# A two-layer attention and expert kernel: slot reads in fours, normalisation two steps later, clears and ranks in another order

### Which function is being tuned?

```python
x = x + tanh(g_xattn[0]) * L0_xattn(layernorm(x), ctx, ...)   # softmax
x = x + tanh(g_ffn[0])   * L0_ffn(layernorm(x), ...)          # top 2 of 8 experts, 128 -> 512 -> 128, gelu
x = x + tanh(g_xattn[1]) * L1_xattn(layernorm(x), ctx, ..., pos_q, pos_k, mask)
                           # biased by -slope * (pos_q - pos_k), e / (1 + sum e)
x = x + tanh(g_ffn[1])   * L1_ffn(layernorm(x), ...)

def ffn(x):                       # both layers in this form
    probs = softmax(x @ w_router)
    topk_w, topk_idx = top_k(probs, 2)
    h = gelu(x @ w1[e] + b1[e]);  y = h @ w2[e] + b2[e]   # for the two e of each row
    return sum(y * topk_w)
```

### What was edited?

SyncE reads up to four offsets of a row of `soff` in one call. It asks for the weights of slots 0 to 3 before it waits for the scattered rows, then for the rows of slots 0 to 3, weights 4 and 5, rows 4 to 7, and from then on for weights of slot s - 2 and rows of slot s. GpSimd finishes the norm of unit u + 1 before it scatters unit u, from unit 1 on. ScalarE converts the query positions in steps 1 and 2 in place of 5 and 6, clears `xd` in steps 3 to 9 in place of 0 to 6, and applies a unit's norm two steps later. After the last step the turns, statistics and ranks of the last units stand in another order, on TensorE and VectorE. The experts' first product stands after two transposes in place of three.

```diff
 def slot_loads(l):
-    for s in range(SLOTS):
-        e = sp.value_load(soff[0:1, 1, s:s + 1], min_val=0, max_val=(E - 1) * SW)
+    held = {}
+    def offset(row, s, top):
+        if s % 4 == 0:
+            n = min(4, SLOTS - s)
+            held[row] = nc.values_load_multi_w_load_instructions(
+                soff[0:1, row, s:s + n], engines=[mybir.EngineType.SP], min_val=0, max_val=top)[1]
+        return held[row][s % 4]
+    def load_weights(s):
+        e = offset(1, s, (E - 1) * SW)
         if s >= WRING:
             sp.wait_ge(sem(f"y_ready{l}"), s - WRING + 1)
         sp.dma_start(WS[:, s % WRING, :], w1b[l][:, bass.ds(e, SW)]).then_inc(sem(f"ws_in{s % WRING}"), 16)
-        if s == 0:
-            sp.wait_ge(sem(f"xd_in{l}"), 16 * PAIRS)
-        r = sp.value_load(soff[0:1, 2, s:s + 1], min_val=0, max_val=E * REGION + (E - 1) * P)
+    def load_rows(s):
+        r = offset(2, s, E * REGION + (E - 1) * P)
         ...
         sp.dma_start(XS[:, s % RING, :], xd[bass.ds(r, P), :]).then_inc(sem(f"xs_in{s % RING}"), 16)
+    for s in range(4):
+        load_weights(s)
+    sp.wait_ge(sem(f"xd_in{l}"), 16 * PAIRS)
+    for s in range(4):
+        load_rows(s)
+    for s in range(4, WRING):
+        load_weights(s)
+    for s in range(4, RING):
+        load_rows(s)
+    for s in range(RING, SLOTS):
+        load_weights(s - RING + WRING)
+        load_rows(s)
+    for s in range(SLOTS - RING + WRING, SLOTS):
+        load_weights(s)
 def dispatch(l):
-    for u in range(NU):
-        if u < NU - 2:
-            finish_xm(l, u)
-        if u == NU - 3:
-            finish_xm(l, u + 1)
-        scatter_rows(l, u)
+    finish_xm(l, 0)
+    scatter_rows(l, 0)
+    finish_xm(l, 1)
+    for u in range(1, NU - 1):
+        if u + 1 < NU - 1:
+            finish_xm(l, u + 1)
+        scatter_rows(l, u)
+    scatter_rows(l, NU - 1)
 # ScalarE, attention step t
-    if l == 0 and t == 5:                      # posf
+    if l == 0 and t == 1:
-    if l == 0 and t == 6:                      # posh
+    if l == 0 and t == 2:
-    if l == 0 and ZPART * t < ZROWS:
-        clear_rows(t)
+    if l == 0 and 3 <= t < 3 + ZPARTS:
+        clear_rows(t - 3)
-        if t == route_step(u) + 1 and u < NU - 3:
+        if t == route_step(u) + 3:
             apply(l, u)
 # ScalarE, routing after the last step
-    for u in range(NU - 2, NU):
-        raw_copy(l, u)
-        if u == NU - 2:
-            apply(l, NU - 3)
+    apply(l, NU - 3)
+    raw_copy(l, NU - 2)
+    raw_copy(l, NU - 1)
 # TensorE, after the last step
+    raw_turn(l, NU - 2)
     out_product(l, NT - 2)
     place(l, NU - 3)
-    raw_turn(l, NU - 2)
+    logits(l, NU - 2)
     out_product(l, NT - 1)
-    logits(l, NU - 2)
 # TensorE, start of the experts
-    for s in range(3):
-        x_turn(s)
-    for s in range(2):
-        up(s)
+    x_turn(0)
+    x_turn(1)
+    up(0)
+    x_turn(2)
+    up(1)
 # VectorE, after the last step
     divide(l, NT - 2)
+    norm_xm(l, NU - 2)
     choose(l, NU - 3)
     divide(l, NT - 1)
     residual(l, NT - 2)
-    norm_xm(l, NU - 2)
     rank(l, NU - 3)
     residual(l, NT - 1)
     choose(l, NU - 2)
-    norm_xm(l, NU - 1)
+    link(measured(l, NU - 1))      # the statistics alone
+    choose(l, NU - 1)
     rank(l, NU - 2)
-    choose(l, NU - 1)
+    own_scale(l, NU - 1)           # the Newton steps and the scale
     rank(l, NU - 1)
```

More of the change, by code:

```diff
@@ L1192, in residual, with measured, norm_xm, own_scale @@
                                          in1=X[:, t, :], op0=ALU.mult, op1=ALU.add).then_inc(sem(f"resid{l}"), 1)
-            def norm_xm(l, u):
+            def measured(l, u):
                 t0, n = UNITS[u]
                 dve.wait_ge(sem(f"resid{l}"), t0 + n)
[L1198 to L1206, removed]
+                return statistics(t0, n)
+            def norm_xm(l, u):
+                measured(l, u).then_inc(sem("guess_ready"), 1)
+            def own_scale(l, u):
+                t0, n = UNITS[u]
+                newton(dve, link, t0, n)
+                dve.scalar_tensor_tensor(out=rstd[:, 2, t0:t0 + n], in0=mv[:, t0:t0 + n, 0], scalar=-1.0,
+                                         in1=rstd[:, 0, t0:t0 + n], op0=ALU.mult, op1=ALU.mult)\
+                   .then_inc(sem("scale_own"), 1)
             def choose(l, u):
```

### What did one profiled run look like?

One profiled execution on the slowest core, in us unless ns is written; L12 is line 12 of the kernel. 1 busy time (PEld: TensorE's weight loads), 2 busy tenths in 40 slices (PEclk: granted clock), 3 DMA queues, 4 the chain that ended last, 5 costly groups with the idle time before them and its releaser, 6 DMA issues.

```text
span 569.2 us, 12375 instructions
## 1 busy us (share of the span) xinstructions
PE 377.7 (66%) x3800; PEld 315.7 (55%) x3800; DVE 353.6 (62%) x1135; ACT 213.5 (38%) x399; POOL 238.1 (42%) x371
## 2 busy tenths in 40 slices
PE   4684871885720878898617898988371198878850
PEld 3263651664610768888505676766251097778850
DVE  3972871895482476666469868989348055555645
ACT  2673853462421222222143645664332022222213
POOL 3498085536464234444404602154357223344340
PEclk9986995997865899999957979999675589999995
DMA  6464750306003656776280203130001356666618
GB/s 194 46 196 148 245 167 1 90 21 210 20 24 91 179 161 192 198 203 195 59 294 3 58 10 67 40 75 25 14 20 57 105 161 192 187 180 183 193 42 222
DMA packets 61903, 67.84 MB, mean 119 GB/s; under 512 B 19387, under 2 KB 41936, under 8 KB 61552
## 3 DMA queue, kind: packets, MB, share of 16 engines
q1 hardware_dynamic: 52320, 48.82, 32.8%
q10 hardware_dynamic: 4976, 9.80, 4.9%
q0 software_dynamic: 4544, 8.44, 4.2%
HBM read 42.44 MB, written 19.37 MB: 109 GB/s over the span
## 4 chain that ended last, share of the span: by engine, by line
PE 21%; SPq 17%; DVE 17%; DMA 14%; issue 13%; POOL 12%; ACT 5%; POOLq 0%; ACTq 0%; DVEq 0%
DMA arenaA<-xd 9%; POOL xd L508 6%; PE PS L874 5%; PE PS L891 4%; SPq L404 4%; PE PS L1062 4%; SPq L401 3%; SPq L371 3%; SPq L398 3%; SPq L408 3%; DVE arenaB L1180 2%; DVE arenaB L1174 2%; DVE arenaB L1373 2%; DVE mx L1166 2%; DMA qaug<-arenaA 1%
## 5 line engine op out<-in xcount | busy, mean ns | idle before, releaser
L579 POOL DMA_INDIRECT yd<-arenaB,sidx x78 | 77.2, 989 | 136.3 <-DVE arenaB L1388 130.4
L754 ACT ACTIVATE arenaB<-arenaB 128x512 f32<-128x512 f32 x78 | 49.1, 630 | 163.9 <-DVE arenaB L1373 163.9
L508 POOL DMA_INDIRECT xd<-XR,dest x64 | 62.7, 980 | 77.3 <-DVE dest L1236 48.9
L874 PE MATMUL PS<-cst,arenaB 128*103 128x128 f32 x384 | 65.2, 313 | 36.0 <-ACT arenaB L696 30.7
L1062 PE MATMUL PS<-arenaB,arenaA 128*128 128x128 f32 x624 | 86.3, 284 | 1.1 <-DVE arenaB L1366 1.1
L1373 DVE TENSOR_TENSOR arenaB<-PS,arenaA 128x512 f32<-128x512 f32 x78 | 53.9, 691 | 49.1 <-PE PS L1062 49.0
L1072 PE MATMUL PS<-W,arenaB 128*128 x624 | 83.3, 277 | 0.2
L718 ACT ACTIVATE arenaA<-PS 103x384 f32<-103x384 f32 x128 | 57.2, 488 | 61.1 <-PE PS L874 56.1
L1062 PEld LDWEIGHTS PS<-arenaB,arenaA 128*128 128x128 f32 x624 | 79.4, 200 | 1.4 <-DVE arenaB L1366 1.4
L874 PEld LDWEIGHTS PS<-cst,arenaB 128*103 128x103 f32 x384 | 52.9, 194 | 46.5 <-ACT arenaB L696 32.7
L1072 PEld LDWEIGHTS PS<-W,arenaB 128*128 128x128 f32 x624 | 75.8, 192 | 0.7 <-issue 0.5
(11 more groups left out here) (143 smaller groups left out, 559.6 us busy)
## 6 DMA issues: line engine op xcount, KB each, us to landing
arenaA<-in_w1b SPq DMA_DIRECT2D x78, 322.0 KB, 3.2
xd<-maskw ACTq DMA_DIRECT2D x6, 1290.0 KB, 6.3
arenaA<-xd SPq DMA_DIRECT2D x78, 64.5 KB, 2.7
qaug<-arenaA SPq DMA_DIRECT2D x72, 64.0 KB
W<-in_w SPq DMA_DIRECT2D x2, 2048.0 KB, 9.3
arenaA<-yd SPq DMA_DIRECT2D x16, 256.0 KB, 4.6
yd<-arenaB,sidx POOLq DMA_INDIRECT x78
xd<-maskw ACTq DMA_DIRECT2D x1, 1032.0 KB, 5.5
```

Source lines behind the costliest of these rows:

```text
L508: pool.indirect_dma_start(xd, bass.IndirectOffsetOnAxis(ap=dest[:, t, k:k + 1], axis=0), XR[:, t, k, :], None).then_inc(sem(f"xd_in{l}"), 16)
L579: pool.indirect_dma_start(yd[l], bass.IndirectOffsetOnAxis(ap=sidx[:, s:s + 1], axis=0), Yb[:, s % 4, :], None, bounds_check=TOPK * B * Q - 1,
L754: act.activation(ge[:, s % 4, :], hb[:, s % 2, :], ACT.Gelu_apprx_tanh)\
L874: last = pe.transpose(bank(4 + m % 2)[0:CH, P * c:P * c + P], Pr[:, t % 2, g, CH * c:CH * c + CH], ident)
```

### How fast was the old version?

| what | before |
|---|---|
| median of 3 runs | 565.41 us |
| the profiled execution's own time | 571.0 us |
| its span | 569.2 us |
| TensorE matmul busy | 377.7 us (66%) |
| VectorE busy | 353.6 us (62%) |
| GpSimd busy | 238.1 us (42%) |
| ScalarE busy | 213.5 us (38%) |
| mean granted TensorE clock | 0.853 |
| layer 0 experts, first wait for rows to last product | about 185 to 281 us |
| layer 1 experts, the same | about 452 to 550 us |

### What was predicted before the run?

It took GpSimd's queue to bound attention and SyncE's queue the experts. The terms, 9 + 10 + 19 + 4 = 42 us off 565.4 us, gave about 523 us, range 506 to 542 us.

### What happened to the run time?

The edit saved 6.7% of the run time.

The changed kernel takes 526.45 us (median of 4 runs, 525.61 to 531.75), the kernel before in the same session 567.81 us (4 runs, 561.83 to 572.03). The ratio is 0.9329, 95% interval 0.9232 to 0.9427: faster by 6.7%. The profiled execution is the 531.75 us run, with a span of 529.9 us and a mean clock of 0.834 against 0.853 before, so the traces show a little less gain than the medians.

A forecast was written before the change was run, and what follows sets the result against it.

The forecast's parts named there:

- forecast 19 us: Experts of both layers together: slots at TensorE's pace and an earlier first product were to save 19 us.
- In the experts SyncE is at its limit: Experts: SyncE's queue, at 2.24 us from one slot's weights to the next, was taken to set the pace.
- 2.15 us were forecast: Experts: with reads in fours and rows two slots further ahead, TensorE sets the pace at about 2.15 us a slot.
- in place of 6 us: Experts: 0.16 us less on each of 39 slots was to save 6 us a layer.
- 3.5 us were forecast: Start of the experts: four weights asked for before and one turn less were to save 3.5 us a layer.
- The 9 us: Layer 0's attention: earlier positions and a later `apply` were to give back 9 us of 12.3 us idle.
- The 5 us: Unit 2's norm, ahead of the scatters and with `apply` later, was to save 5 of 6.7 us in each layer.
- the 2 us for unit 4's earlier norm: End of attention: unit 4's earlier norm starts the last scatters sooner, an estimated 2 us a layer.
- forecast 7 us: Layer 1's attention: 5 us for unit 2's norm wait and 2 us for unit 4's earlier norm.
- The way to the other side: Late clears and weights' transfers leave only the first 9 us, ending at 556 us; within 2% was given 0.05.

### Why was the prediction right, and where it was not?

The change made the kernel faster by 6.7%, 567.81 to 526.45 us, where 523 us were forecast in a range of 506 to 542 us. The largest part comes from the order in which SyncE asks for rows and weights: with these requests and the new start of the experts alone, attention and routing as before, the kernel took 547.78 us (ratio 0.9653), and both expert stages fell from 105.6 and 107.8 us to 96.0 and 95.8 us. The rest is attention, 10.2 us in layer 0 and 6.4 us in layer 1. The total was nearer the mark than its terms: the experts gave more than was forecast and layer 0's attention less, and that the two nearly cancel is luck.

**The experts: forecast 19 us, measured 23 us in the two traces, for a reason only half right.** The step that failed was "In the experts SyncE is at its limit", read from 2.24 us between one slot's weights and the next, with reads in fours as the first means against it. With every offset read by itself again and the new order kept, SyncE still took 2.24 us a slot, and the stages took 96.1 and 97.3 us. The queue's rate was not what had to go; it was the waits on top of it, and what the rows were tied to. Before, the rows of slot s were asked for behind the weights of slot s, and these behind the buffer that slot s - 6 frees, so SyncE stood 10.8 us for VectorE, with a queue that needs 2.20 and 2.24 us of the 2.35 and 2.37 us of a slot and can't catch up, and TensorE waited 39 times for rows, 66.2 us, of which the two stages' heads, with 16.4 us the longest, were about 33 us. The forecast had no term for the 10.8 us. Now the rows of slot s stand behind the weights of slot s - 2, and four slots' weights are asked for while the last scatters still run; TensorE waits for rows 3 times. Undoing it shows the same: reads in fours with the old order took 557.37 us, and 111.4 and 110.2 us in the experts, longer than before the change. There a read of four, about 1.9 us, holds up rows that have no time in hand. With the new order the reads in fours do shorten a slot, from 2.19 and 2.21 us with single reads to 2.12 and 2.11 us, measured between scatters into `yd`, and give part of it back at the stage's start.

The size was short because the forecast took one stretch of 20 us, at 2.31 us a slot, for the whole stage. Seven such stretches at full clock before the change had 2.21 to 2.54 us, 2.39 us in the mean; six after it had 2.04 to 2.28 us, 2.13 us in the mean, where 2.15 us were forecast. From one slot's scatter into `yd` to the next it was 2.35 and 2.37 us before and is 2.12 and 2.11 us now, which is 8.6 and 10.0 us a layer in place of 6 us. The start was sized about right: from the last row scatter to the first up product 10.3 us before in both layers, 7.2 and 7.5 us after, so 3.1 and 2.8 us where 3.5 us were forecast.

The Trainium skill's page "DMA: Bandwidth & Descriptors", section "Latency and other measured facts", puts the floor of a `tensor_load` at about 600 ns and says that the compiler unrolls it by four. Measured here, the load itself is 0.27 us for one value, below that floor, and 0.87 us for four. With its register work one value costs the queue about 0.55 us and four about 1.9 us, so that four together save little.

**Layer 0's attention: forecast 9 + 5 + 2 = 16 us, measured 10.2 us.** The 9 us were for a stall in which ScalarE waits for GpSimd, which finishes the query positions before the first unit's norm. It was there: from step 9 to step 10 it was 19.9 us before and is 6.3 us now, 13.6 us where 9 us were forecast. It is the earlier positions that took it away, for with the norm's waits alone put back as before it stays at 6.3 us.

The 5 us were for the same wait at unit 2, behind eight scatters, and the 2 us for unit 4's earlier norm. This step failed: from step 10 to the last row scatter it is 73.2 us in place of 74.0 us, 0.8 us for the 7 us that were forecast. The wait is real, as with the norm's waits put back and the clears left late the kernel took 546.07 us, ScalarE stood 9.53 us behind GpSimd's norm and eight scatters, and the same stretch took 84.2 us. But against the kernel before, whose clears were early, its removal hardly shows. Why not stays open; the granted clock from about step 15 on was 0.85 before (136 to 160 us) and 0.75 after (128 to 150 us), and what that cost was not tried.

The forecast left out two things. The first four steps became 3.8 us shorter (28.6 to 24.8 us; the attention of before took 26.7 us for them in another run), with TensorE's longest wait for the query copies at 2.0 us in place of 7.2 us. And there is a new wait: GpSimd's long operations on the query positions moved forward with ScalarE's conversions, on to the statistics of the first unit, and two `tensor_scalar` of VectorE over four numbers a partition took 3.48 and 4.35 us in place of 0.17 us, each until GpSimd's operation of 5.44 or 4.50 us ended. Step 6 took 13.6 us in place of 6.1 us. With those GpSimd operations behind the first norm the kernel took 518.60 us (ratio 0.9110), and layer 0's attention 136.3 us, 7.5 us less. That is 17.7 us in all against the 16 us that were forecast, but the nearness is luck: 13.6 us are the first stall's, 4.1 us the first four steps', 0.7 us come from step 10 on, and 0.7 us are lost between.

By the Trainium skill's page "SBUF — State Buffer", section "SBUF: two separate sides", VectorE and GpSimd share a pair of ports as an exclusive lock, held for a whole instruction, and, whichever starts first, the other one waits: a VectorE operation in a mode that uses both its ports is one of those that do. The trace agrees as far as it goes: GpSimd's operations started first, at 62.60 and 68.12 us against 64.59 and 68.31 us, and VectorE's ended within 0.04 us of them. In which mode VectorE's ran, no trace here shows.

**Layer 1's attention: forecast 7 us, measured 6.4 us.** The size fits the two traces, but not at like clock. The granted clock from 300 to 390 us was 0.93 before and 0.89 after, and this stage varied from 125.1 to 131.2 us among five kernels that have the same program for it. At 0.94 it took 127.4 us, 10.2 us less than before; and at 0.98 it took 125.4 us, 9.5 us less than the 134.9 us at 0.97 with SyncE's requests alone changed. So the change is worth nearer 10 than 7 us there, from one execution each. Putting the norm's waits back gave 130.3 us at 0.98, about 5 us of it, as was forecast for them.

**The way to the other side did not come about.** The rival was that the late clears hold the first scatters and the query copies, and that the weights' transfers set the pace of a slot. The late clears did hold the first scatters: GpSimd waited 28.7 us for them in the changed kernel and started at 105.59 us.

```profile
105.59 1.22 POOL L532 DMA_INDIRECT xd<-XR,dest  x1 [28.72 <-DMA xd<-maskw]
```

That cost little if anything: with the clears back in steps 0 to 6 a kernel whose positions already stood behind the norm, and whose GpSimd waited 12.0 us for the clears, took 515.88 us against 518.60 us, no difference that can be told. TensorE waited 7.1 us in all for the weights' transfers, so they did not set the pace either.

### What carries over to other kernels?

When a queue that issues transfers in order feeds two rings, look at what each request stands behind, not only at how fast the queue goes: asking for rows two slots earlier, and for four slots' weights before the stage starts, took 9.5 us off a stage of 105.6 us with the queue's own 2.24 us a slot unchanged, and the reads in fours without it made the stage longer. When long GpSimd work is moved, look at which small VectorE operations it will meet: 0.17 us can become 4.35 us, and all engines wait for it. And when a total comes out as forecast, hold each term against its own stretch: here 7 us forecast for one stretch were 0.8 us, and another gave 13.6 us for 9 us.

### What was not expected of the hardware?

- A VectorE `tensor_scalar` on fp32 in SBUF, 128x4, waited out a GpSimd operation: 3.48 and 4.35 us against 0.17 us. VectorE's reductions and subtractions from PSUM (1.50 us for two) that met the same GpSimd operations did not slow down, nor did `bn_stats` from SBUF (0.86 us for four, at 63.28 us beside GpSimd's 62.60 to 68.04 us). A `tensor_tensor` with both inputs in SBUF took its usual 0.23 us, at 80.06 us beside a GpSimd operation of 75.96 to 81.40 us, in the kernel with the positions behind the norm.
- Four offsets in one read took 0.87 us for the load and about 0.25 us a value after it, 1.9 us together, against about 0.55 us for one alone. It saves little queue time, and it is one long block ahead of every fourth request.
